# A new order of calls on every engine, the first chunk's chain in halves, and the rest of x ahead of xa

### Which function is being tuned?

```python
x = L0_attn_x                    # (4, 1024, 256) f32
xn = layernorm(x)
# attention part, on xn
xs = layer_norm(xn, ln_sc_w, ln_sc_b)
y = silu(xs @ fc_w + fc_b)
theta = (xs @ phz_w + phz_b) * scale                 # summed over the tokens: the turns
s = layer_norm(Re(row * cumsum(xs / row) + exp(conv_f) * last_conv), ln_in_w, ln_in_b)
x1 = s * y + xn
ff = silu(layer_norm(x1, ln_ffn_w, ln_ffn_b) @ fc1_w + fc1_b) @ fc2_w + fc2_b
# tree part, on xn
gate = sigmoid((xn @ Wq.T) @ routers.T)              # 255 nodes, 8 levels
tree = (leaf_probs(gate) @ leaf_values) @ Wout_w.T + Wout_b
out = x + (x1 + ff) + tree
```

### Which lines change?

The loop over steps stays only for the later steps. The first ones are written out call by call, and the calls stand in another order on all engines, in the loop too, where one pass now has fc1 and fc2 from m = 6 of one chunk to m = 5 of the next. Of chunk 0 most of the chain runs on halves, so that each call has its own wait and signal. `x_low` no longer waits for `xa`; `x_affine` waits for `x_low` instead. Shared semaphores of the weights become one for each. The loads of `raw_phz` and `raw_fc` move from ScalarE's queue to SyncE's, those of `vec_rows` and `scale_row` to ScalarE's, `raw_wq` behind the routers.

```diff
+        def done(c, k):
+            return 2 * c + (2 if k is None else k + 1)
+        def half(k, n):
+            return slice(0, n) if k is None else slice(k * n // 2, (k + 1) * n // 2)
+        def both(k):
+            return 2 if k is None else 1
...
             def x_affine(c, k):
                 if has(c):
-                    wait(act, cx_ready, c)
-                    wait(act, sx_ready, c)
+                    act.wait_ge(xl_ready, K * c + k + 1)
+                    wait(act, cx_ready, 2 * c)
+                    wait(act, sx_ready, 2 * c)
...
             def x_low(c, k):
                 if has(c):
                     dve.wait_ge(xh_ready, K * c + k + 1)
-                    dve.wait_ge(xa_ready, K * c + k + 1)
-                    low(xl[:, k, :], b_feat[:, k, :], xh[:, k, :], xl_ready)
+                    low(xl[:, k, :], b_feat[:, k, :], xh[:, k, :]).then_inc(xl_ready, 1)
...
-            def times_sine(c):
-                if has(c):
-                    dve.wait_ge(sin_ready, c + 1)
-                    v.tensor_tensor(sx[:, :, :], sin_t[:, :, :], xa[:, :, :], ALU.mult).then_inc(sx_ready, 1)
+            def times_sine(c, k=None):
+                if has(c):
+                    dve.wait_ge(sin_ready, done(c, k))
+                    dve.wait_ge(xa_ready, done(c, k))
+                    part = half(k, K)
+                    v.tensor_tensor(sx[:, part, :], sin_t[:, part, :], xa[:, part, :], ALU.mult).then_inc(sx_ready, both(k))
...
 # VectorE, after the functions
             x_sums(0)
             x_parts(0)
-            before_all()
-            for s in STEPS[1:]:
-                x_low(s, 0)
-                add_parts(s - 1)
...
-                if s == 0:
-                    gate_low()
-                    bias_rows()
-                turn_sum(s, 0)
...
-                if s == 0:
-                    fc1_low()
-                    hidden_bias()
...
-                times_cosine(s)
...
+            scale_phase_weight()
+            negated_im()
+            y_weight_low()
+            x_sums(1)
+            x_parts(1)
+            phase_weight_low()
+            x_low(0, 0)
+            x_low(0, 1)
+            head_biases()
+            bias_rows()
+            x_sums(2)
+            turn_sum(0, 0)
+            gate_weight_low()
+            turn_sum(0, 1)
+            fraction(0, 0)
+            x_parts(2)
+            fraction(0, 1)
+            times_sine(0, 0)
+            times_cosine(0, 0)
+            sine_sum(0, 0)
+            cosine_sum(0, 0)
+            times_sine(0, 1)
...
+            cosine_sum(0, 1)
+            turned_sine(0, 1)
+            turned_cosine(0, 1)
+            x_low(1, 0)
+            add_parts(0, 1)
+            tree_top(0)
+            h_row_sums(0)
+            x_low(1, 1)
+            h_row_parts(0)
+            tree_bottom(0)
+            turn_sum(1, 0)
+            hidden_weight_low()
+            turn_sum(1, 1)
...
+            x1_row_sums(0, 1)
+            hidden_biases()
+            x1_row_parts(0)
...
+            x2_low(0, 1)
+            cosine_sum(1, 1)
...
 # TensorE, after the functions
+            transpose_vectors()
+            bias_of_head()
+            x_transpose(0, 0)
+            routers_transpose()
+            x_transpose(0, 1)
+            fold_gates()
+            phase_product(0, 0)
+            phase_product(0, 1)
+            y_product(0, 0)
+            y_product(0, 1)
+            pe.wait_ge(routers_copied, 1)
+            leaves_transpose()
+            gate_product(0)
+            x_transpose(1)
+            pe.wait_ge(leaves_copied, 1)
+            h_transpose(0, 0)
+            fold_leaves()
+            h_transpose(0, 1)
+            bias_of_hidden()
...
+            xn2_transpose(0, 0)
+            xn2_transpose(0, 1)
+            x_transpose(2)
+            fc1(0, 0)
+            fc1(0, 1)
+            fc1(0, 2)
+            pe.wait_ge(x2l_ready, 2)
+            h_transpose(1)
+            fc2(0, 0)
...
```

More of the change, by code:

```diff
@@ L194, in has, with piece @@
             return 0 <= c < N
-        STEPS = range(-1, N + 4)
+        def done(c, k):
+            return 2 * c + (2 if k is None else k + 1)
+        def piece(c, k):
+            return done(c, k if c in SPLIT else None)
+        def half(k, n):
+            return slice(0, n) if k is None else slice(k * n // 2, (k + 1) * n // 2)
+        def both(k):
+            return 2 if k is None else 1
         block = ctx.enter_context(nc.Block())
@@ L203, in load_x @@
                 if has(c):
-                    wait(sp, xn_ready, c - 1)
+                    wait(sp, xn_ready, 2 * (c - 1))
                     sp.dma_start(x_t[c % 2][:, :, :], x_chunks[c]).then_inc(x_loaded[c % 2], 16)
@@ L222, in _ @@
             sp.dma_start(raw_fc2, fc2_w.rearrange("(m p) n -> p m n", p=P)).then_inc(fc2_loaded, 16)
-            for s in STEPS:
+            for s in range(N + 3):
                 if s + 2 >= 2:
@@ L288, in _ @@
             norm0_ratio(0)
[L289 to L300, removed]
+            norm0_scale(1)
+            norm0_ratio(1)
+            fc2_rest(0)
+            norm0_scale(2)
+            fc2_rest(1)
+            fc2_rest(2)
+            fc2_rest(3)
+            norm_h_scale(0)
+            norm_1_scale(0)
+            add_x(0)
+            norm0_ratio(2)
+            norm_h_scale(1)
+            for s in range(2, N + 1):
+                norm0_scale(s + 1)
+                norm0_ratio(s + 1)
                 norm_1_scale(s - 1)
-                if s == 1:
-                    fc2_rest(2)
-                    fc2_rest(3)
+                add_x(s - 1)
+                norm_h_scale(s)
         @block.scalar
@@ L375, in normalise_h @@
                     act.wait_ge(h_shift, c + 1)
-                    wait(act, hnT_ready, c)
+                    wait(act, hnT_ready, 2 * c)
                     for t in range(T):
@@ L380, in normalise_h, with inner_affine, normalise_1, x2_high @@
                     ins.then_inc(hn_ready, 1)
-            def inner_affine(c):
+            def inner_affine(c, k=None):
                 if has(c):
[L384 to L391, removed]
+                    act.wait_ge(hnT_ready, done(c, k))
+                    wait(act, sytok_ready, 2 * c)
+                    for j in range(K)[half(k, K)]:
+                        a.activation(s_t[:, j, :], a_feat[:, j, :], ACT.Identity, bias=col["ln_in_b"][:, j:j + 1],
+                                     scale=col["ln_in_w"][:, j:j + 1]).then_inc(s_ready, 1)
+            def normalise_1(c, k=None):
                 if has(c):
                     act.wait_ge(x1_shift, c + 1)
-                    wait(act, xn2T_ready, c)
-                    for t in range(T):
+                    wait(act, xn2T_ready, 2 * c)
+                    for t in range(T)[half(k, T)]:
                         ins = a.activation(xn2[:, t, :], x1[c % 2][:, t, :], ACT.Identity, bias=shift_1[:, t:t + 1],
                                            scale=pow_1[:, t:t + 1])
-                    ins.then_inc(xn2_ready, 1)
-            def x2_high(c):
+                    ins.then_inc(xn2_ready, both(k))
+            def x2_high(c, k=None):
                 if has(c):
-                    act.wait_ge(xn2T_ready, c + 1)
+                    act.wait_ge(xn2T_ready, 2 * c + 2)
                     wait(act, hidpre_ready, M * (c - 1))
-                    a.activation(x2h[c % 2][:, :, :], a_feat, ACT.Copy).then_inc(x2h_ready, 1)
+                    part = half(k, K)
+                    a.activation(x2h[c % 2][:, part, :], a_feat[:, part, :], ACT.Copy).then_inc(x2h_ready, both(k))
             def leaf_high(c):
@@ L413, in hidden_full @@
                 if has(c):
+                    if c == 0 and m == 0:
+                        act.wait_ge(hid_bias, 1)
+                        act.wait_ge(fc2_low, 2)
                     act.wait_ge(hidpre_ready, M * c + m + 1)
@@ L433, in before_all, with scaled_high, y_weight_high @@
                 act.wait_ge(cols_T, 1)
                 a.activation(cols[:, :], out_ps[:, 0, 0:ROWS], ACT.Copy).then_inc(cols_ready, 1)
+            def scaled_high(dst, raw, name):
                 act.wait_ge(cols_ready, 1)
+                for k in range(K):
+                    ins = a.activation(dst[:, k, :], raw[:, k, :], ACT.Identity, scale=col[name][:, k:k + 1])
+                return ins
+            def y_weight_high():
                 act.wait_ge(fc_loaded, 16)
-                for k in range(K):
-                    ins = a.activation(fc_h[:, k, :], raw_fc[:, k, :], ACT.Identity, scale=col["ln_sc_w"][:, k:k + 1])
@@ new lines, in leaf_weight_high @@
+                a.activation(leaf_h[:, :, :], leaf_ps, ACT.Copy, scale=1.0 / LEAVES).then_inc(leaf_w_high, 1)
+            vector_columns()
+            y_weight_high()
+            normalise0(0, 0)
+            normalise0(0, 1)
+            phase_weight_high()
+            copy_routers()
+            x_high(0, 0)
+            x_high(0, 1)
+            x_affine(0, 0)
```

(299 more changed lines are left out.)

494 lines of the change are left out of this document (211 added, 283 removed).

### What does the profiler show before the change?

How to read it: one execution, slowest core, us unless ns; L and a number is a source line. 1 busy time by engine, 2 the same in 40 slices (tenths; PEclk the granted TensorE clock), 3 DMA queues, 4 the chain that set the end, 5 groups by cost and what they waited for, 6 DMA issues and landing times.

```text
span 379.7 us, 5893 instructions
## 1 busy us (share of the span) xinstructions
PE 341.4 (90%) x2189; PEld 307.5 (81%) x2189; DVE 299.1 (79%) x644; ACT 237.3 (62%) x389; POOL 73.4 (19%) x94
## 2 busy tenths in 40 slices
PE   3467937749999999999999999999999999999995
PEld 3356735638999889988998899889988998899894
DVE  4335699999898989898999799979998888854312
ACT  3528234775697549854985498649863975656421
POOL 3302005452220312120411131022202030120000
PEclk9999668798999999999999999999999999999999
DMA  6940100050013011401050103010301030103101
GB/s 185 267 143 2 56 0 0 1 112 0 3 55 57 0 58 46 67 1 57 6 106 0 58 1 57 0 57 1 57 0 58 0 55 2 58 0 57 55 2 55
DMA packets 15833, 17.03 MB, mean 45 GB/s; under 512 B 576, under 2 KB 15453, under 8 KB 15805
## 3 DMA queue, kind: packets, MB, share of 16 engines
q1 hardware_dynamic: 10893, 11.55, 9.3%
q0 software_dynamic: 4368, 4.59, 8.2%
q10 hardware_dynamic: 544, 0.52, 0.4%
HBM read 12.47 MB, written 4.19 MB: 44 GB/s over the span
## 4 chain that ended last, share of the span: by engine, by line
PE 82%; DVE 11%; ACT 2%; issue 2%; DMA 1%; POOL 0%; DVEq 0%; POOLq 0%
PE out_ps L818 30%; PE hid_ps L818 24%; PE slot_b L818 16%; PE slot_a L825 5%; PE slot_a L831 4%; PE slot_b L825 2%; DVE sc L609 2%; DMA x_t<-in_L_attn_x_dram 1%; DVE turns L598 1%; PE out_ps L943 1%; DVE ss L609 1%; DVE frac L604 1%; DVE cx L617 1%; DVE sx L622 1%; ACT xn_t L320 1%
## 5 line engine op out<-in xcount | busy, mean ns | idle before, releaser
L416 ACT ACTIVATE late<-hid_ps,hid_b 128x512 f32<-128x512 f32 x64 | 43.8, 684 | 50.2 <-PE hid_ps L818 42.4
L818 PE MATMUL out_ps<-fc_h,hh 128*128 128x256 f32 x256 | 73.5, 287 | 0.0
L818 PE MATMUL out_ps<-fc_h,hl 128*128 128x256 f32 x256 | 72.3, 282 | 0.0
L818 PE MATMUL out_ps<-fc_l,hh 128*128 128x256 f32 x256 | 72.0, 281 | 0.0
L571 DVE TENSOR_TENSOR hl<-late,hh 128x512 fp32r<-128x512 f32 x64 | 42.6, 682 | 19.8 <-ACT hh L421 19.8
L818 PE MATMUL hid_ps<-x2h,fc_h 128*128 128x512 f32 x128 | 52.6, 411 | 2.7 <-DVE leaf_l L756 2.7
L818 PE MATMUL hid_ps<-x2l,fc_h 128*128 128x512 f32 x128 | 51.1, 399 | 0.0
L818 PE MATMUL hid_ps<-x2h,fc_l 128*128 128x512 f32 x128 | 51.1, 399 | 0.0
L818 PEld LDWEIGHTS out_ps<-fc_h,hh 128*128 128x128 f32 x256 | 48.3, 189 | 2.4 <-DVE late L701 0.7
L818 PEld LDWEIGHTS out_ps<-fc_l,hh 128*128 128x128 f32 x256 | 48.3, 189 | 1.7
L818 PEld LDWEIGHTS out_ps<-fc_h,hl 128*128 128x128 f32 x256 | 48.2, 188 | 0.0
(11 more groups left out here) (148 smaller groups left out, 865.9 us busy)
## 6 DMA issues: line engine op xcount, KB each, us to landing
x_t<-in_L_attn_x_dram SPq DMA_DIRECT2D x8, 512.0 KB, 3.5
late<-in_L_attn_x_dram POOLq DMA_DIRECT2D x8, 512.0 KB, 6.0
out_dram<-late SPq DMA_DIRECT2D x8, 512.0 KB, 3.0
late<-in_L_attn_fc_w_dram SPq DMA_DIRECT2D x2, 1024.0 KB, 11.5
late<-in_L_attn_phz_w_dram ACTq DMA_DIRECT2D x1, 256.0 KB, 4.7
late<-in_L_attn_fc_w_dram ACTq DMA_DIRECT2D x1, 256.0 KB, 5.2
late<-in_L_ffn_Wq_dram SPq DMA_DIRECT2D x1, 256.0 KB, 5.6
late<-n_L_ffn_leaf_values_dram SPq DMA_DIRECT2D x1, 256.0 KB, 10.1
```

Of the source, the lines that this page charges most:

```text
L416: a.activation(hid[m % 2], hid_ps[:, m % 2, :], ACT.Silu, bias=hid_b[:, m:m + 1]).then_inc(hid_ready, 1)
L818: ins = t_.matmul(dst, w, m, start=start and i == 0, stop=stop and i == len(terms) - 1, skip_group_check=True)
```

### What were the times without the change?

| | |
|---|---|
| time, 3 runs | 381.86 us (381.36 to 383.13) |
| profiled execution | 381.46 us, span 379.7 us |
| PE busy | 341.4 us, 90% |
| DVE busy | 299.1 us, 79% |
| ACT busy | 237.3 us, 62% |
| POOL busy | 73.4 us, 19% |

### What did the forecast say?

TensorE's first fc1, set by VectorE, was taken to bound the kernel. Terms 7.6 + 0.7 + 2 + 1.2 - 1 - 2 gave fc1 8.5 us earlier; forecast 373.5 us, range 368 to 380.

### Did it help?

Run time went down by 2.7%.

The changed kernel takes 371.75 us (median of 4 runs, 370.24 to 372.71) against 381.61 us before in the same runs; the ratio is 0.9726, 95% interval 0.9688 to 0.9764. That is 9.9 us less, against 8.4 forecast (381.9 to 373.5). The profiled run is the longest of the four, 372.71 us.

A forecast was written before the change was run, and what follows sets the result against it.

The forecast's parts named there:

- What bounds the kernel: Whole kernel: end set by when TensorE first gets fc1 (83.83 us), that by VectorE finishing x2l of chunk 0 (83.08 us).
- The wait for the bias: VectorE ahead of the first product with the cosine: its 7.62 us standing for the hidden layer's bias goes away.
- The halves: Chunk 0 on VectorE: some fourteen more instructions cost about 1 us, shorter calls waiting more often for ScalarE about 2 us.
- The low part of x without waiting for the affine x: VectorE: low part of x no longer stands behind xa, a few tenths to 1 us, 0.7 us in the sum.
- The first turn sum: VectorE, chunk 0: no longer waits for the gate weight's low part, 2 us earlier than 27.09 us; chunk 2's load may hold it.
- A decayed sum of chunk 1 that falls behind x2l: VectorE before fc1: one decayed sum of chunk 1 moves behind x2l, gaining about 1.2 us.
- A little clock back: Stretches at clock 0.66 and 0.83: fewer gaps may return a little clock, mostly not TensorE's time to lose; no size given.
- The loop: Steady loop on TensorE: can't gain, may lose a few tenths of a us per chunk.
- The rival in which each of five passes leaves TensorE 2 us short: New loop order, VectorE with 36.78 us of work in 40: about 383.4 us against the gain; no chance of its own.

### Why was the prediction right in direction and size, and which of its terms were wrong?

The main cause of the 9.9 us (381.61 to 371.75) is that VectorE no longer stands 7.62 us, with sine and cosine ready, for a bias that only the hidden layer needs. With that bias taken late on TensorE and VectorE, and of the rest only the small addition of the leaf bias on VectorE moved, the old kernel went from 381.84 to 373.86 us. With the bias put back early in the changed kernel it took 377.86 us instead of 371.75. The first turn sum that starts 1.85 us earlier and the chunk in halves add to it.

- **What bounds the kernel.** The prediction said that the end follows from when TensorE first gets fc1, and that from VectorE. Right: first fc1 moved from 83.83 to 74.37 us, and in eight kernels the span beyond it was 295.7 to 296.7 us. But the prediction took the low part of the normalised x1 (x2l, done at 83.08 us) for the last call that fc1 needs. The last was the leaf weight's low part right behind it, done at 83.68 us, which fc1 does not read and waited for only because the weights shared a semaphore. In the changed kernel that call comes ahead of the last half of x2l, and fc1 starts 0.06 us behind x2l instead of 0.75; the sum has no term for that.
- **The wait for the bias, priced at 7.6 us.** Right as a mechanism, too high net, since the prediction booked nothing for the producer that comes next. VectorE's idle time between the first turn sum (27.09, now 25.24 us) and fc1 fell by about 5.4 us: 7.62 + 0.32 before, 2.57 now. The 2.57 us are new: TensorE computes the bias, 6.72 us, ahead of chunk 1's phase product. Where only VectorE's calls were moved in the old kernel, a wait of 5.08 us for chunk 1's affine x, which TensorE's transpose behind the bias held up, took its place, and 3.3 us were left.
- **The halves, booked as a cost of 1 us for instructions and 2 us for waits.** This is the step that failed, and in its sign. Without halves the changed kernel took 377.10 us; with the fold of the leaf weights also put ahead of the transpose of h 374.75 us, and with the hidden bias late besides 374.34 us. So by these medians the halves bring 2.6 to 5.4 us. The ratios to the kernel before, 0.9842 (0.9807 to 0.9877) and 0.9828 (0.9788 to 0.9868) for the last two, stay apart from the changed kernel's 0.9726 (0.9688 to 0.9764). Without halves VectorE stands 0.52 and 2.39 us for a whole rounding and a whole sine of ScalarE; with halves it has the other half to work on, and its only wait between the first turn sum and fc1 is the 2.57 us. The instructions are fewer than booked, 8 more before fc1 and not 14 (132 against 125, with one decayed sum moved behind). They cost about the 1 us: VectorE's work until fc1 went from 56.80 to 56.33 us though a decayed sum of 1.27 us left it, so 0.8 us came in. It is the 2 us of waits that did not come.
- **The low part of x without waiting for the affine x, priced at 0.7 us.** Nothing of it shows, and no kernel varied it alone. For chunk 0 it starts at 18.87 instead of 16.57 us, since the row statistics of chunk 1 stand in front and wait 5.23 us for their load. For chunk 1 the kernel before had no wait there.
- **The first turn sum, 2 us earlier.** It was 1.85 us. It no longer waits for the gate weight, but for the load of chunk 2's x (3.17 us), which the prediction named.
- **A decayed sum of chunk 1 that falls behind x2l, 1.2 us.** It does, 1.27 us at 74.23 us.
- **A little clock back.** Nothing that shows: the mean granted clock is 0.89 up to the first fc1, 0.88 before.
- **The loop.** It was forecast to gain nothing and perhaps lose some tenths per chunk. TensorE has no gap in it, 40.00 of 40 us, and the span beyond the first fc1 went from 295.9 to 296.5 us. The rival in which each of five passes leaves TensorE 2 us short did not come about. The new order without halves and with the bias late (374.34 us) is no faster than the old order with the bias late (373.86 us), so the order and the new queues have, in that form, brought nothing that shows.

The direction was right for the reason given, but that the sum was near the mark (8.5 us forecast for fc1, 9.46 measured) was partly luck, since two errors met: the bias and the affine x were priced about 3 us too high together, and the halves 3 us against the change when they were for it. The shares of bias and halves do not add up: the late bias alone brought the old kernel 8.0 us and the halves are worth at least 2.6, more than the 9.9 together. What the halves are worth within the 2.6 to 5.4 us stays open.

### What carries over to other kernels?

Before a steady loop look at each engine's list for a call that waits for something nobody needs yet: 7.62 us stood here in front of a bias first used some 40 us later. Move it on the engine that computes it as well as on the one that takes it, or the next producer takes the gain: in the old kernel 3.3 us against 8.0. In a fill, where one chunk's chain runs alone, halves let one engine work on one half while another makes the other; here, where the chain alternates between ScalarE and VectorE, that gained 2.6 us or more with the extra instructions paid. And look at what a shared semaphore counts: in the old kernel it had fc1 wait some 0.7 us for a weight that fc1 does not read.

### What did the runs show of the hardware that was not expected?

The 32 small products of the hidden bias (one column each, f32) took from 3.63 to 6.83 us for the same work in the eight traces. The windows view of the changed kernel, then of the one without halves and with the fold first, over that stretch:

```profile
38.60:44.70 6.10, 3.77 (x25) 3.19 (x26) 6.10 (x7) 4.79 (x7) 6.02 (x5) 1.00 0.02 4
44.70:51.40 6.70, 6.70 (x35) 6.70 (x33) 6.49 (x27) 1.04 (x2) 1.89 (x3) 0.51 0.00 0
```

```profile
47.00:50.70 3.70, 3.67 (x34) 3.58 (x32) 3.53 (x17) 0.00 (x0) 0.19 (x1) 0.99 0.00 0
```

At a granted clock of 0.51, the lower level of 1.2 GHz, they took 6.72 us; at 0.99, so 2.4 GHz, 3.63 us. In the other six traces the time also goes by the mean clock over the stretch: 4.05 us at 0.87, 4.33 at 0.82, 4.71 at 0.75, 4.73 at 0.74 (two traces) and 6.83 at 0.50. The weight loads are busy almost all of the time at either level (6.70 of 6.70 us and 3.58 of 3.70), so with one column to a product it is probably they that set the pace, and they too take about twice as long at the lower level. In the changed kernel TensorE had been busy 3.77 of the 6.10 us before the clock fell. The Trainium skill, "TensorE: Matmul & The Clock Gate", section "What's actually happening", says that the clock has these two levels and follows how busy TensorE has lately been; the two rows agree on the levels, and these traces do not separate what made the clock fall in one and not in the other. The difference of 3.1 us lies on the path here, and is of the size of the spread between runs of one kernel (372.16 to 376.08 us with the fold first). The traces hold one run of each, so that it makes the spread is likely and not shown.

x of chunk 0 is there earlier in the kernels in which the weights of phase and y stand behind it on its own queue; that this is the reason is not shown, as other loads changed queues with them. VectorE's first row statistics start at 4.53 to 4.63 us in the five traces with the new queues, at 5.49 to 5.70 us in the three where ScalarE's queue loads those weights at the same time. Nothing of it is kept: ScalarE now waits 4.65 us for the y weight and normalises from 9.75 us, as before from 9.73 us.
